# A batch norm with three attention gates: row sums, column taps and the last image's scaled halves rearranged

## The chip, the cores and the metric

The kernel runs on one core of a Trainium2 chip. The metric is the time of one execution on the device in microseconds (us); the median of several runs counts, and lower is better.

A core has five engines that run in parallel, each through a queue of its own in program order: PE (TensorE, matmuls, with its weight loads as PEld), DVE (VectorE), ACT (ScalarE), POOL (GpSimd) and SP (SyncE, which here issues the large transfers). They meet in semaphores: an instruction adds to one when it ends, and another engine's queue waits until the count is reached. SBUF is the working memory of 128 partitions, PSUM the memory that TensorE writes.

## The reference

`x` has the shape (16, 256, 128, 128): images N, channels C, rows H, columns W, all in float32.

```python
mean = x.mean(axis=(0, 2, 3)); var = x.var(axis=(0, 2, 3))
x_norm = (x - mean) * rsqrt(var + 1e-5) * bn_w + bn_b
def zpool(z): return stack([z.max(axis=1), z.mean(axis=1)], axis=1)
def gate(z, w, b): return sigmoid(conv7x7(zpool(z), w, b))
o1 = gate over the rows swapped with the channels * x_norm      # pools over H
o2 = gate over the columns swapped with the channels * x_norm   # pools over W
o3 = gate(x_norm, wS, bS) * x_norm                              # pools over C
out = x + gamma * (o1 + o2 + o3) / 3
```

The mean and variance go over all images, so `x` is read once for them (phase 1), and again for the output (phase 2).

## The kernel before, in words

**Phase 1** (`sweep1` on every engine, lines 483 to 505 on POOL, 584 to 609 on ACT, 768 to 805 on DVE, 907 to 958 on PE) goes image by image over 16 tiles of 8 rows, each 128 partitions by 2 channel halves by 1024 pixels. The whole image lies in SBUF, and SP loads a tile of the next image as soon as all four engines have used that of this one (lines 313 to 324). For each half of a tile:

- ACT squares it and sums the squares (L590), 32 instructions per image.
- DVE keeps the maximum over rows of the signed tile in PSUM (L776 for the first tile, L780 for the others), and L800 reduces it at the image's end. It writes `hmax_raw`; ACT makes `hmax` of it (L599).
- PE transposes every row of 128 columns and so sums over H into `conv_ps` (L915).
- The sums along W have two ways. For the tiles in `FOLDED` (12 of 16) POOL adds the left half of each row to the right half (L493), folds again (L496), for every fourth of them once more (L500), and DVE reduces the rest into `wsum` (L792). For the tiles in `GROUP` (1, 5, 9, 13) PE transposes strided columns into `turn_ps` (`group_w`, 16 matmuls), and ACT copies two such tiles at a time to SBUF (L595, after the squares of tiles 7 and 15).

At the image's end PE sums the copies into `csum_ps` with a mask as the second operand (L936, two matmul records per tile), waits for `pools_ready` (ACT's `hmax`), transposes `hmax` and then `wsum` into the same bank, and signals `pools_turned`. ACT waits for that, copies the three pools (L605, L606), sends them to DRAM (L609), waits until its copies are written (`pools_out`) and goes on with the next image's squares. DVE waits for `pools_turned` ahead of the next image's first reduction into `wsum` (L786). POOL adds the row sums to a total (`add_h`, L426) ahead of its third fold. A fold waits until the fold two before it has been reduced (`fold_used`).

**Phase 2** goes image by image, last one first loaded, through 32 steps; step `s` scales unit `s` (half of a tile) of this image and pools unit `s + 26`, some of it already of the next. ACT normalises a unit into `normed` (L633) and writes a scaled half into one of two places in `scaled` (L689, free once the unit two before it is used up). PE builds the summed gates of a unit in one of two PSUM places (`spread`, L1127). DVE reduces pairs of normed units by maxima (L854, L864) and multiplies gates by scaled halves (L881, `gate_unit`); for steps 1, 5, 15, 19 and 23 POOL multiplies instead (L539). POOL adds the product to the image (L545, `add_x`), SP stores it and reloads the place with the next image.

In steps 11, 12 and 13 POOL also makes a pooled map each of the next image (`normalise_pool`, L513 and L516). PE convolves the first of them with 14 column taps of two matmul records each in the steps of `H_CONV` (14 to 19; `conv_h`, L1012), at the end of the step, behind that step's `spread` of unit `s + 1`. The first of these waits for all three maps (`z_pooled`).

In **the last image** nothing is pooled any more after step 6. From step `TAIL` = 12 on two of four scaled halves lie in `normed`, so that four places are used in turn, and DVE does the addition itself for every third unit (`DVE_ADDS`, L899).

The lines that the change touches, printed with what calls them:

Of the kernel before, what the change touches and what calls it, by code (L numbers as in the profile page):

```python
# [12 lines left out]
TAPS = 7  # L13
# [3 lines left out]
def triple_gate_kernel(nc, x, bn_w, bn_b, w_h, b_h, w_w, b_w, w_s, b_s, gamma, out):  # L17
# [39 lines left out]
    IDENTS = 11  # L57
    GROUP = (1, 5, 9, 13)
    FOLDED = [k for k in range(TILES) if k not in GROUP]
    GROUPED = UNITS // len(GROUP)  # L60
    WIDE = TPX // P
# [24 lines left out]
    POOLS_BACK, POOLS = min(S_MAX) + 1, range(11, 14)  # L86
    H_CONV = {14 + n: range(2 * TAPS * n // 6, 2 * TAPS * (n + 1) // 6) for n in range(6)}
    H_SIGMOID = max(H_CONV) + 1
# [4 lines left out]

    TAIL = 12
    DVE_ADDS = range(TAIL, 2 * TILES, 3)
    assert TAIL % 4 == 0 and TAIL > UNITS - LEAD

    with ExitStack() as ctx:
# [39 lines left out]
        folded2 = fold2.rearrange("p b (f r w) -> p b f r w", f=HALVES, w=W // 4)  # L138
        grouped = normed[:, 0, 1, :].rearrange("p (t c) -> p t c", c=C)
        h_total = normed[:, 1, 1, TPX - C:TPX]  # L140
# [48 lines left out]
        grouped_out = sem("grouped_out")  # L189
        masked = sem("masked")  # L190
        h_added = sem("h_added")
        fold_used = sem("fold_used")
# [59 lines left out]
        def scaled_unit(s, last):  # L252

            if last and s >= TAIL and s % 4 >= 2:
                return normed[:, 0, s % 2, :]
            return scaled[:, s % 2, :]
# [25 lines left out]
        def folds(n, i):  # L282

            return n * len(FOLDED) + i

        def third(i):

            return i % 4 == 3

        def thirds(n, i):  # L290
            return n * (len(FOLDED) // 4) + i // 4

# [100 lines left out]
        def _(pool):  # L393
# [83 lines left out]
            def sweep1(n, first=False):  # L477

                for i, k in enumerate(FOLDED):
# [90 lines left out]
        def _(act):  # L570
# [13 lines left out]
            def sweep1(n, first=False):  # L584
                for k in range(TILES):
                    act.wait_ge(loaded[k], 16 * (n + 1))
                    for f in range(HALVES):
                        if not (first and k == 0 and f == 0):
                            act.wait_ge(squared, tile(n, k) * HALVES + f)
                        act.activation(square_junk, image[:, k, f, :], ACT.Square, bias=col(SHIFT, f),  # L590
                                       accum_out=squares[:, n, k, f:f + 1]).then_inc(squared, 1)
                    if k in (GROUP[1] + 2, GROUP[3] + 2):
                        half = int(k > GROUP[2])
                        act.wait_ge(w_grouped, GROUPED * (n * len(GROUP) + 2 * half + 2))
                        act.activation(grouped[:, 2 * half:2 * half + 2].rearrange("p t c -> p (t c)"),  # L595
                                       turn_ps[:, half, :], ACT.Identity).then_inc(grouped_out, 1)
                act.wait_ge(h_maxed, n + 1)
# [155 lines left out]
        def _(dve):  # L753
# [14 lines left out]
            def sweep1(n, first=False):  # L768
                for k in range(TILES):
# [140 lines left out]
        def _(pe):  # L910
# [7 lines left out]
            def sweep1(n, first=False):  # L918
# [15 lines left out]
                for t, k in enumerate(GROUP):  # L934
                    pe.wait_ge(grouped_out, 2 * n + t // 2 + 1)
                    pe.matmul(csum_ps[:, C:2 * C], row_mask[:, MASK_AT - k * ROWS:MASK_AT - k * ROWS + P], grouped[:, t],  # L936
                              start=t == 0, stop=False, skip_group_check=True)
                pe.wait_ge(pools_ready, n + 1)
                pe.wait_ge(fold_used, folds(n + 1, 0))
                for f in range(HALVES):  # L940
                    turn(csum_ps[:, f * P:(f + 1) * P], hmax[:, f], start=False)
                for f in range(HALVES):
                    last = turn(csum_ps[:, C + f * P:C + (f + 1) * P], wsum[:, f], start=False)
                last.then_inc(pools_turned, 1)

            def group_w(n, k, first=False):

                t = GROUP.index(k)
                if not first and t % 2 == 0:
                    pe.wait_ge(grouped_out, 2 * (n - 1) + t // 2 + 1)  # L950
                    pe.wait_ge(bands_ready, FLIPS)
                for f in range(HALVES):
                    at = t % 2 * C + f * P
                    for w in range(WIDE):
                        last = turn(turn_ps[:, t // 2, at:at + P], image[:, k, f, w::WIDE],
                                    start=t % 2 == 0 and f == 0 and w == 0, stop=w == WIDE - 1)
                last.then_inc(w_grouped, GROUPED)

# [244 lines left out]
```

## Time and profile before

| | us |
|---|---|
| median of 3 runs | 2582.8 |
| lowest and highest | 2582.32, 2585.59 |
| the profiled execution's own time | 2578.75 |
| its span, first to last instruction | 2577.0 |

The span falls into phase 1 (to about 830 us), a filling stage in which the last image is pooled (to about 890 us), 15 images of about 106 us each in phase 2, and the last image's end (from about 2510 us). A view by windows gives the busy time of each engine in a stretch, a timeline the instructions in order of time, and the waits by whom an engine waited for. A row's idle time is that of the engine just before the instruction, with the instruction that released it; on POOL and PE successive instructions overlap a little, so starts are the better measure of a step.

### The profile page before, as it was taken

The numbers are of one execution on the slowest core, as the hardware profiler recorded it, in microseconds if no ns is written. First come the engines' busy times: TensorE is split into PE (matmuls) and PEld (weight loads), VectorE is DVE, ScalarE is ACT, GpSimd is POOL, SyncE is SP. The second block draws the span as 40 slices with busy tenths as digits, with TensorE's granted clock in tenths as the row PEclk, the third lists the DMA queues.
The fourth block names the chain that finished last, engine by engine and source line by source line (L and its number), as shares of the span: only waits on it lengthen the run. The fifth ranks groups of instructions, "written<-read, shape, count | busy, mean of one in ns | idle before, by whom it ended". The sixth has DMA issues, their size and how long they took to land.

```text
span 2577.0 us, 57264 instructions
## 1 busy us (share of the span) xinstructions
PE 1933.6 (75%) x20056; PEld 1360.1 (53%) x20056; DVE 2444.1 (95%) x1747; ACT 2092.2 (81%) x2538; POOL 2259.0 (88%) x1287
## 2 busy tenths in 40 slices
PE   6788788878877767777777677777677777777774
PEld 5788778878877434344444444444344444434441
DVE  7899999999998999999999999999999999999997
ACT  6788888888887688888888888888888888888774
POOL 8899999999997598988889889888898998988887
PEclk9889889889887787778677787777878767777775
DMA  9999999999990099999999999999999999999985
GB/s 336 409 399 363 355 329 357 353 340 348 354 355 18 18 323 329 320 318 325 321 325 323 320 323 320 319 318 320 317 324 328 327 323 324 323 313 330 310 308 217
DMA packets 254637, 810.74 MB, mean 315 GB/s; under 512 B 48378, under 2 KB 59940, under 8 KB 254500
## 3 DMA queue, kind: packets, MB, share of 16 engines
q1 hardware_dynamic: 251096, 802.33, 88.9%
q10 hardware_dynamic: 3404, 6.30, 0.6%
q8 instruction: 121, 1.98, 0.3%
q14 instruction: 16, 0.13, 0.0%
HBM read 532.19 MB, written 276.34 MB: 314 GB/s over the span
## 4 chain that ended last, share of the span: by engine, by line
issue 33%; POOL 28%; DMA 19%; ACT 8%; DVE 4%; PE 3%; SPq 2%; ACTq 1%; POOLq 1%; DVEq 0%
POOL image L545 21%; DMA out<-image 16%; ACT normed L590 6%; POOL gates_sb L539 4%; DMA image<-in_x 3%; PE csum_ps L936 1%; DVE wmax L854 1%; SPq L378 1%; DVE cmax_b L864 1%; DVE scaled L881 1%; ACTq L590 1%; POOL scaled L493 1%; POOL gate_ws L528 1%; POOL z_h L513 1%; POOL ws_parts L525 1%
## 5 line engine op out<-in xcount | busy, mean ns | idle before, releaser
L545 POOL TENSOR_TENSOR image<-image,scaled 128x1024 f32<-128x1024 f32 x424 | 999.7, 2366 | 180.0 <-DVE scaled L881 179.2
L633 ACT ACTIVATE normed<-image,small 128x1024 f32<-128x1024 f32 x512 | 631.6, 1235 | 150.8 <-DMA image<-in_x 107.1
L689 ACT ACTIVATE scaled<-image,small 128x1024 f32<-128x1024 f32 x502 | 620.4, 1236 | 125.0 <-POOL image L545 122.3
L590 ACT ACTIVATE normed<-image,small 128x1024 f32<-128x1024 f32 x512 | 589.3, 1151 | 75.7 <-issue 15.5
L854 DVE TENSOR_REDUCE wmax<-normed 128x16 f32<-128x2048 f32 x256 | 581.1, 2270 | 21.2 <-ACT normed L633 20.4
L864 DVE TRANSPOSE_TENSOR_REDUCE cmax_b<-normed 128x64 f32<-128x2048 f32 x256 | 588.9, 2301 | 0.0
L780 DVE SCALAR_TENSOR_TENSOR gates_ps<-image,small,gates_ps 128x1024 f32<-128x1024 f32 x480 | 587.1, 1280 | 0.0
L1003 PE MATMUL csum_ps<-normed,mean_strip 128*32 128x128 f32 x8192 | 419.0, 339 | 196.9 <-ACT normed L633 180.3
L881 DVE TENSOR_TENSOR scaled<-gates_ps,scaled 128x1024 f32<-128x1024 f32 x427 | 512.5, 1201 | 33.4 <-PE gates_ps L1127 17.4
L915 PE MATMUL conv_ps<-ident,image 128*128 128x128 f32 x4096 | 488.1, 282 | 26.0 <-ACT normed L606 14.7
L915 PEld LDWEIGHTS conv_ps<-ident,image 128*128 128x128 f32 x4096 | 474.9, 147 | 33.0 <-issue 27.5
L493 POOL TENSOR_TENSOR scaled<-image 128x1024 f32<-128x1024 f32 x192 | 456.9, 2380 | 19.2 <-DVE wmax L792 12.8
L1003 PEld LDWEIGHTS csum_ps<-normed,mean_strip 128*32 128x32 f32 x8192 | 244.3, 130 | 421.5 <-ACT normed L633 325.9
L1127 PE MATMUL gates_ps<-pix,gw_stack 54*128 54x512 bf16 (+2 forms) x1024 | 398.3, 479 | 71.5 <-DMA pix<-via_s 33.2
L496 POOL TENSOR_TENSOR cmax_b<-scaled 128x512 f32<-128x512 f32 x192 | 247.5, 1289 | 15.0
L545 POOL TENSOR_TENSOR image<-image,gates_sb 128x1024 f32<-128x1024 f32 x75 | 178.3, 2377 | 5.9
L1127 PEld LDWEIGHTS gates_ps<-pix,gw_stack 54*128 54x128 bf16 (+2 forms) x1024 | 61.5, 100 | 223.0 <-issue 130.7
L539 POOL TENSOR_TENSOR gates_sb<-gates_sb,scaled 128x1024 f32<-128x1024 f32 x75 | 177.4, 2365 | 0.0
L1012 PE MATMUL conv_ps<-z_h,bands 128*128 128x256 f32 x448 | 140.3, 448 | 42.2 <-POOL z_w L516 42.2
L792 DVE TENSOR_REDUCE wmax<-cmax_b 128x16 f32<-128x512 f32 x192 | 117.5, 612 | 51.6 <-POOL cmax_b L496 27.3
L1012 PE MATMUL conv_ps<-z_w,bands 128*64 128x128 f32 (+1 forms) x1792 | 149.0, 323 | 4.9 <-ACT gate_h_col L704 4.9
L1012 PEld LDWEIGHTS conv_ps<-z_w,bands 128*64 128x64 f32 (+1 forms) x1792 | 123.0, 165 | 49.2 <-issue 49.2
(113 smaller groups left out, 1664.5 us busy)
## 6 DMA issues: line engine op xcount, KB each, us to landing
image<-in_x SPq DMA_DIRECT2D x256, 1024.0 KB, 7.5
out<-image SPq DMA_DIRECT2D x512, 512.0 KB, 5.2
image<-in_x SPq DMA_DIRECT2D x480, 512.0 KB, 5.0
kept_pools<-normed ACTq DMA_DIRECT2D x16, 384.0 KB, 3.8
z_h<-kept_pools SPq DMA_DIRECT2D x32, 128.0 KB, 3.7
pix<-via_s SPq DMA_DIRECT2D x240, 12.0 KB
bands<-via_lines SPq DMA_DIRECT2D x1, 2688.0 KB, 11.8
z_w<-kept_pools SPq DMA_DIRECT2D x16, 128.0 KB, 4.8
```

Of the source, the lines that this page charges most:

```text
L493: pool.tensor_tensor(folded[:, b], px[:, :, :, 0:W // 2], px[:, :, :, W // 2:W], ALU.add).then_inc(fold_ready, 2 * HALVES if k - 1 in GROU ...
L545: pool.tensor_tensor(image[:, r, f, :], image[:, r, f, :], product, ALU.add).then_inc(added, 1)
L590: act.activation(square_junk, image[:, k, f, :], ACT.Square, bias=col(SHIFT, f), accum_out=squares[:, n, k, f:f + 1]).then_inc(squared, 1)
L633: act.activation(normed[:, k % 2, f, :], image[:, k, f, :], ACT.Identity, scale=col(A, f), bias=col(D, f)).then_inc(normed_ready, 1)
L689: act.activation(scaled_unit(s, last), image[:, r, f, :], ACT.Identity, scale=col(A3, f), bias=col(D3, f)).then_inc(scaled_ready, 1)
L780: op = dve.scalar_tensor_tensor(out=gates_ps[:, f, :], in0=image[:, k, f, :], scalar=col(SIGN, f), in1=gates_ps[:, f, :], op0=ALU.mult, op ...
L854: dve.tensor_reduce(wmax[:, :, k * ROWS:(k + 1) * ROWS], normed[:, k % 2].rearrange("p f (r w) -> p f r w", w=W), AX.X, ALU.max).then_inc( ...
L864: dve.tensor_reduce(cmax_b[:, :, :, :, k * QUADS:(k + 1) * QUADS].rearrange("p f b r q -> p f q r b"), normed[:, k % 2].rearrange("p f (q ...
L881: dve.tensor_tensor(unit_px, gates_ps[:, f, :], unit_px, ALU.mult).then_inc(gated, 1)
L915: return pe.matmul(dst, src, ident[:, :], start=start, stop=stop, is_transpose=True, skip_group_check=True)
L1003: last = pe.matmul(csum_ps[group, 0:W], window, normed[:, k % 2, f, px:px + W], start=(at == 0 and f == 0), stop=(f == HALVES - 1), tile_p ...
L1127: last = pe.matmul(gates_ps[:, f, q * QPX:(q + 1) * QPX], gw_stack[0:rows, g, f * P:(f + 1) * P], pix[0:rows, g % 2, px:px + QPX], start=F ...
```

## The change

Three parts, independent of each other.

1. Phase 1. `GROUP` has five tiles (1, 4, 7, 10, 13), so that `FOLDED` has 11; ACT copies them in three portions (tiles 1 and 4 after the squares of tile 5, 7 and 10 after 11, 13 after 15), the fifth through a reused place of `turn_ps` into a free part of `gates_sb`. Every second fold, the first and the last among them, has the third step. As 11 is odd, the first fold of an image waits until the last fold of the image before has been reduced. PE transposes `wsum` ahead of its wait for `pools_ready` and signals `w_turned`, for which DVE waits in place of `pools_turned`; `hmax` is transposed after that wait. `add_h` stands ahead of POOL's fifth fold in place of the third.
2. Phase 2. The column taps go into steps 15 to 19: 2, 3, 3, 3, 3 taps in place of 2, 2, 3, 2, 2, 3 in steps 14 to 19.
3. Last image. `TAIL` is 8 in place of 12, six places are used in turn (four in `normed`, two in `scaled`), and DVE adds units 9, 13, 17, 21, 25 and 29 in place of 12, 15, 18, 21, 24, 27 and 30.

```diff
-    GROUP = (1, 5, 9, 13)
+    GROUP = (1, 4, 7, 10, 13)
...
-    GROUPED = UNITS // len(GROUP)
+    GROUPED = (8, 6, 6, 6, 6)
+    COPIES = {GROUP[1] + 1: (0, 1), GROUP[3] + 1: (2, 3), GROUP[4] + 2: (4,)}
...
-    H_CONV = {14 + n: range(2 * TAPS * n // 6, 2 * TAPS * (n + 1) // 6) for n in range(6)}
+    H_CONV = {15 + n: range(2 * TAPS * n // 5, 2 * TAPS * (n + 1) // 5) for n in range(5)}
...
-    TAIL = 12
-    DVE_ADDS = range(TAIL, 2 * TILES, 3)
+    TAIL, TAIL_SLOTS = 8, 6
+    DVE_ADDS = range(TAIL + 1, 2 * TILES, 4)
...
-        grouped = normed[:, 0, 1, :].rearrange("p (t c) -> p t c", c=C)
+        grouped = [normed[:, 0, 1, t * C:(t + 1) * C] for t in range(4)] + [gates_sb[:, C:2 * C]]
...
-            if last and s >= TAIL and s % 4 >= 2:
-                return normed[:, 0, s % 2, :]
+            slot = (s - TAIL) % TAIL_SLOTS
+            if last and s >= TAIL and slot < 4:
+                return normed[:, slot // 2, slot % 2, :]
...
-            return i % 4 == 3
+            return i % 2 == 0
...
-                    if not first and i == 2:
+                    if not first and i == 4:
                         add_h(n - 1)
...
-                        pool.wait_ge(fold_used, folds(n, i) - 1)
+                        pool.wait_ge(fold_used, folds(n, i) - (i > 0))
...
-                    if k in (GROUP[1] + 2, GROUP[3] + 2):
-                        half = int(k > GROUP[2])
-                        act.wait_ge(w_grouped, GROUPED * (n * len(GROUP) + 2 * half + 2))
-                        act.activation(grouped[:, 2 * half:2 * half + 2].rearrange("p t c -> p (t c)"),
-                                       turn_ps[:, half, :], ACT.Identity).then_inc(grouped_out, 1)
+                    if k in COPIES:
+                        first_t, last_t = COPIES[k][0], COPIES[k][-1]
+                        act.wait_ge(w_grouped, n * UNITS + sum(GROUPED[:last_t + 1]))
+                        to = grouped[4] if first_t == 4 else normed[:, 0, 1, first_t * C:(last_t + 1) * C]
+                        act.activation(to, turn_ps[:, first_t // 2 % 2, 0:len(COPIES[k]) * C], ACT.Identity
+                                       ).then_inc(grouped_out, 1)
...
-                before = s - 4 if last and s >= TAIL + 4 else s - 2
-                if last and s in (TAIL + 2, TAIL + 3):
+                before = s - TAIL_SLOTS if last and s >= TAIL + 4 else s - 2
+                if last and TAIL <= s < TAIL + 4:
...
-                        dve.wait_ge(pools_turned, n)
+                        dve.wait_ge(w_turned, n)
...
-                    pe.wait_ge(grouped_out, 2 * n + t // 2 + 1)
+                    pe.wait_ge(grouped_out, len(COPIES) * n + t // 2 + 1)
...
-                pe.wait_ge(pools_ready, n + 1)
                 pe.wait_ge(fold_used, folds(n + 1, 0))
                 for f in range(HALVES):
-                    turn(csum_ps[:, f * P:(f + 1) * P], hmax[:, f], start=False)
+                    last = turn(csum_ps[:, C + f * P:C + (f + 1) * P], wsum[:, f], start=False)
+                last.then_inc(w_turned, 1)
+                pe.wait_ge(pools_ready, n + 1)
                 for f in range(HALVES):
-                    last = turn(csum_ps[:, C + f * P:C + (f + 1) * P], wsum[:, f], start=False)
+                    last = turn(csum_ps[:, f * P:(f + 1) * P], hmax[:, f], start=False)
                 last.then_inc(pools_turned, 1)
...
-                if not first and t % 2 == 0:
-                    pe.wait_ge(grouped_out, 2 * (n - 1) + t // 2 + 1)
+                if not first and t == 0:
+                    pe.wait_ge(grouped_out, len(COPIES) * n)
                     pe.wait_ge(bands_ready, FLIPS)
+                if t == 4:
+                    pe.wait_ge(grouped_out, len(COPIES) * n + 1)
```

## Rows read from the trace of the kernel before

**Rows 1.** Page, part 1: busy us, share of span and count of each engine

```profile
PE 1933.6 (75%) x20056; PEld 1360.1 (53%) x20056; DVE 2444.1 (95%) x1747; ACT 2092.2 (81%) x2538; POOL 2259.0 (88%) x1287
```

**Rows 2.** Windows: bounds and length us; busy us and count by engine; clock; DMA; GB/s

```profile
114.20:170.70 56.50, 40.92 (x345) 39.18 (x343) 47.02 (x48) 48.46 (x81) 46.56 (x29) 0.93 1.03 410
269.60:319.00 49.40, 41.29 (x332) 40.00 (x332) 46.96 (x47) 42.07 (x71) 46.40 (x29) 0.88 0.94 347
1850.70:1956.50 105.80, 75.89 (x915) 42.58 (x914) 103.46 (x62) 87.77 (x89) 94.01 (x50) 0.79 0.96 323
```

**Rows 3.** Waits, 200 to 800 us: waiting line <- releaser: total us, times, longest

```profile
ACT normed L605 <- PE csum_ps L915: 29.2, 12, 2.4
```

**Rows 4.** Timeline, ScalarE, one image's end: start us, us, operation, [idle before <- releaser]

```profile
371.49 0.58 ACT L595 ACTIVATE normed<-turn_ps 128x512 f32<-128x512 f32 x1
371.97 0.68 ACT L599 ACTIVATE normed<-normed,small 128x128 f32<-128x128 f32 x2
375.08 0.38 ACT L605 ACTIVATE normed<-conv_ps 128x256 f32<-128x256 f32 x1 [2.43 <-PE csum_ps L915]
377.06 1.15 ACT L590 ACTIVATE normed<-image,small 128x1024 f32<-128x1024 f32 x1 [1.10 <-issue]
...
420.87 0.58 ACT L595 ACTIVATE normed<-turn_ps 128x512 f32<-128x512 f32 x1
```

**Rows 5.** Timeline, TensorE, at the same end of an image

```profile
372.12 2.07 PE L936 MATMUL csum_ps<-normed,gates_sb 128*128 128x256 f32 x4 [9.25 <-ACT normed L595]
373.99 0.63 PE L915 MATMUL csum_ps<-ident,normed 128*128 128x128 f32 x2
374.42 0.63 PE L915 MATMUL csum_ps<-ident,wmax 128*128 128x128 f32 x2
```

**Rows 6.** Timeline, VectorE, at the same end of an image

```profile
368.42 2.34 DVE L800 TENSOR_REDUCE normed<-gates_ps 128x128 f32<-128x1024 f32 x2
...
375.19 0.69 DVE L792 TENSOR_REDUCE wmax<-cmax_b 128x16 f32<-128x512 f32 x1 [1.84 <-PE csum_ps L915]
```

**Rows 7.** Timeline, ScalarE, squares beside a copy in the middle of an image

```profile
397.54 1.15 ACT L590 ACTIVATE normed<-image,small 128x1024 f32<-128x1024 f32 x1
...
401.97 1.15 ACT L590 ACTIVATE normed<-image,small 128x1024 f32<-128x1024 f32 x1 [0.21 <-ACT normed L590]
```

**Rows 8.** Timeline, GpSimd, folds of the first image, rows of 35 to 66 us

```profile
35.03 2.37 POOL L493 TENSOR_TENSOR scaled<-image 128x1024 f32<-128x1024 f32 x1
...
38.72 2.38 POOL L493 TENSOR_TENSOR scaled<-image 128x1024 f32<-128x1024 f32 x1
...
65.36 0.73 POOL L500 TENSOR_TENSOR cmax_b<-cmax_b 128x256 f32<-128x256 f32 x1
```

**Rows 9.** Waits, 880 to 2460 us, columns as in rows 3

```profile
PE conv_ps L1012 <- POOL z_w L516: 42.2, 15, 3.7
...
DVE scaled L881 <- PE gates_ps L1127: 14.4, 15, 1.1
```

**Rows 10.** Timeline, VectorE, units 16 and 18 of one image

```profile
1369.75 1.23 DVE L881 TENSOR_TENSOR scaled<-gates_ps,scaled 128x1024 f32<-128x1024 f32 x1 [1.13 <-PE gates_ps L1127]
...
1376.44 1.20 DVE L881 TENSOR_TENSOR scaled<-gates_ps,scaled 128x1024 f32<-128x1024 f32 x1
```

**Rows 11.** Timeline, ScalarE, scaled half of unit 18 of that image

```profile
1375.07 1.24 ACT L689 ACTIVATE scaled<-image,small 128x1024 f32<-128x1024 f32 x1 [2.42 <-POOL image L545]
```

**Rows 12.** Timeline, TensorE, three column taps of that image

```profile
1379.15 1.46 PE L1012 MATMUL conv_ps<-z_h,bands 128*128 128x256 f32 x6
```

**Rows 13.** Timeline, GpSimd, additions of the last image

```profile
2538.03 4.65 POOL L545 TENSOR_TENSOR image<-image,scaled 128x1024 f32<-128x1024 f32 x2 [2.30 <-DVE scaled L881]
...
2571.53 2.34 POOL L545 TENSOR_TENSOR image<-image,normed 128x1024 f32<-128x1024 f32 x1 [2.30 <-DVE normed L881]
```

**Rows 14.** Timeline, VectorE, additions of the last image

```profile
2528.29 1.22 DVE L899 TENSOR_TENSOR image<-image,scaled 128x1024 f32<-128x1024 f32 x1
...
2540.34 3.43 DVE L899 TENSOR_TENSOR image<-image,normed 128x1024 f32<-128x1024 f32 x1
```

More of the change, by code:

```diff
@@ L57, in triple_gate_kernel @@
     IDENTS = 11
-    GROUP = (1, 5, 9, 13)
+    GROUP = (1, 4, 7, 10, 13)
     FOLDED = [k for k in range(TILES) if k not in GROUP]
-    GROUPED = UNITS // len(GROUP)
+    GROUPED = (8, 6, 6, 6, 6)
+    COPIES = {GROUP[1] + 1: (0, 1), GROUP[3] + 1: (2, 3), GROUP[4] + 2: (4,)}
+    assert sum(GROUPED) == UNITS
     WIDE = TPX // P
@@ L91, in triple_gate_kernel @@
     assert max(STACK_NEW) < UNITS and min(POOLS) > min(S_MAX) and min(EARLY) > max(SIGMOID) - UNITS
-    TAIL = 12
-    DVE_ADDS = range(TAIL, 2 * TILES, 3)
-    assert TAIL % 4 == 0 and TAIL > UNITS - LEAD
+    TAIL, TAIL_SLOTS = 8, 6
+    DVE_ADDS = range(TAIL + 1, 2 * TILES, 4)
+    assert TAIL % 2 == 0 and TAIL > UNITS - LEAD + 1
     with ExitStack() as ctx:
@@ L190, in triple_gate_kernel @@
         masked = sem("masked")
+        w_turned = sem("w_turned")
         h_added = sem("h_added")
@@ L286, in third @@
         def third(i):
-            return i % 4 == 3
+            return i % 2 == 0
         def thirds(n, i):
-            return n * (len(FOLDED) // 4) + i // 4
+            return n * ((len(FOLDED) + 1) // 2) + (i + 1) // 2
         OUT_ROWS = {UP: slice(0, H // 2), LOW: slice(H // 2, H)}
@@ L934, in sweep1 @@
                 for t, k in enumerate(GROUP):
-                    pe.wait_ge(grouped_out, 2 * n + t // 2 + 1)
-                    pe.matmul(csum_ps[:, C:2 * C], row_mask[:, MASK_AT - k * ROWS:MASK_AT - k * ROWS + P], grouped[:, t],
+                    pe.wait_ge(grouped_out, len(COPIES) * n + t // 2 + 1)
+                    pe.matmul(csum_ps[:, C:2 * C], row_mask[:, MASK_AT - k * ROWS:MASK_AT - k * ROWS + P], grouped[t],
                               start=t == 0, stop=False, skip_group_check=True)
-                pe.wait_ge(pools_ready, n + 1)
                 pe.wait_ge(fold_used, folds(n + 1, 0))
                 for f in range(HALVES):
-                    turn(csum_ps[:, f * P:(f + 1) * P], hmax[:, f], start=False)
+                    last = turn(csum_ps[:, C + f * P:C + (f + 1) * P], wsum[:, f], start=False)
+                last.then_inc(w_turned, 1)
+                pe.wait_ge(pools_ready, n + 1)
                 for f in range(HALVES):
-                    last = turn(csum_ps[:, C + f * P:C + (f + 1) * P], wsum[:, f], start=False)
+                    last = turn(csum_ps[:, f * P:(f + 1) * P], hmax[:, f], start=False)
                 last.then_inc(pools_turned, 1)
@@ L954, in group_w @@
                     for w in range(WIDE):
-                        last = turn(turn_ps[:, t // 2, at:at + P], image[:, k, f, w::WIDE],
+                        last = turn(turn_ps[:, t // 2 % 2, at:at + P], image[:, k, f, w::WIDE],
                                     start=t % 2 == 0 and f == 0 and w == 0, stop=w == WIDE - 1)
-                last.then_inc(w_grouped, GROUPED)
+                last.then_inc(w_grouped, GROUPED[t])
             sweep1(0, True)
```

## The prediction

> **What bounds the kernel now.** The page comes first: DVE is busy for 95% of the span, POOL 88%, ACT 81%, PE 75% [rows 1]. An average over stages says little, so the next view is the windows by stage [rows 2]. Three things are to be seen there. In phase 1 an image takes 49.40 us and DVE is busy for 46.96 of it; in phase 2 an image takes 105.8 us and DVE is busy for 103.46. An early stretch moved 410 GB/s, the later images of phase 1 only 347: memory is not what sets their period. An image has 16.8 MB, 41 us at the higher rate.
>
> The waits name the bound of phase 1. ACT, whose busy time looks small, waits only at an image's end, for PE, by 2.43 us each time (29.2 us over 12 images [rows 3]). The timeline shows a closed loop: last square done at 371.49, next image's first square at 377.06, last square of that image done at 420.87 [rows 4]. That is 5.57 us of tail and 43.81 us of squares without a gap, together 49.38: the period. So one microsecond off the tail is one off each image, until another engine's loop is longer.
>
> Phase 2 has no such single loop; there the question is what is late next.
>
> **Part 1, the tail of an image.** Before: the copy of two tiles starts at 371.49, PE's selecting matmuls at 372.12, four of them until 373.99 (0.47 each), two transposes in 0.43, two more ending 0.63 later, and ACT goes on at 375.08 [rows 4, 5]. From there to the next square are 1.98 us, unchanged. After: the last portion is one tile; a 128x256 copy from PSUM took 0.38 [rows 4]. PE starts 0.05 behind it, as before, with two selecting matmuls (0.94), `wsum` (0.43), `hmax` (0.63), and ACT needs 0.03 to start: 0.38 + 0.05 + 0.94 + 0.43 + 0.63 + 0.03 = 2.46 in place of 3.59. That saves 1.13 us.
>
> I take nothing for the reordering itself. ACT's maxima copies are done 0.28 + 0.68 = 0.96 after the squares, if they follow the shorter copy as they followed the longer; PE gets to `hmax` only at 1.80. DVE's own maxima ended at 370.76, before ACT's squares [rows 6]. Nobody waits for the maxima; the gain comes from four selecting matmuls becoming two. DVE is released 0.6 us ahead of ACT, but DVE is not the loop.
>
> Against this stands a third copy. With one copy amid them three squares took 4.43 us, from 397.54 to 401.97 [rows 7]; without, one takes 1.365 (20.48 us for the 15 starts from 377.06 to 397.54 [rows 4, 7]), three 4.10. A copy costs 0.33. Net 1.13 - 0.33 = 0.80 us per image, 15 images: 12.0 us.
>
> What must cover the rest: PE gets a fifth group of 16 transposes, under 2 us beside 41 busy of 49.4 [rows 2], in a stage where it finishes each image 9.25 us ahead of ACT [rows 5]. POOL loses a fold of 3.69 us and gains three third steps. In the first image eight folds, two with a third step, took 35.03 to 66.09, so a third step is (31.06 - 8 x 3.69) / 2 = 0.77 [rows 8]. After: 11 x 3.69 + 6 x 0.77 + 0.7 for `add_h` = 45.9 us per image, 2.7 below the new period of 48.6. Within that, POOL's first fold now waits for DVE's last reduction of the image before, and DVE has 48.6 - 46.96 = 1.6 us or more to spare. I cost both at nothing, and keep it as a rival. The moved `add_h` waits for the same release of ACT at a place that POOL reaches some 8 us later, so it stops waiting; 0.
>
> In the first image POOL is the bound, since it has constants to build: ACT waits there for DVE, and DVE for POOL's last folds. Seven folds are left of those eight, four with a third step: 28.9 us, 2.1 less. The maxima are waited for here, and the two transposes that left that place took 0.43. So 2.5 us. Phase 1 in sum: **14.5 us**. Bounds: 11 (copies dearer, a PE start later) to 16.
>
> **Part 2, the column taps.** Once per image PE waits for the third pooled map, 42.2 us over 15 images, and once per image DVE waits for PE, 14.4 us [rows 9]. This is one event: DVE waits 1.13 us for unit 16's gates, because PE stands at the taps ahead of that `spread` [rows 10]. A step later the map is there and this wait goes. What is late next? Unit 18. Its scaled half is written by ACT from 1375.07, after 2.42 us of waiting for POOL's addition of unit 16, and ends at 1376.31 [rows 11]; DVE multiplied at 1376.44 [rows 10]. So DVE can gain 0.07 there, not 1.13, and the rest becomes a wait for POOL, which here works through three maps and an on-POOL unit without a pause. 15 images by 0.07: **1 us**. Bounds: 0 to 14.4. PE's load per step does not pass what it had: three taps took 1.46 us [rows 12] and stood in two of the six steps, now in four in a row, in steps of 3.3 us. If they were late, the next `spread` would be; I cost that at nothing, since the PE stall of 2.8 us ahead of them is gone.
>
> **Part 3, the last image.** Before, three units take one cycle: two additions on POOL, 4.65 us, and 2.30 of waiting for DVE, 6.95 in all [rows 13]. DVE's addition takes 1.22 us where POOL is idle or just ending, and 3.43 where POOL adds at the same time [rows 14]: they exclude each other. After, with six places, four units take one cycle. If DVE gets in between two of POOL's additions, a cycle is 3 x 2.32 + 1.1 = 8.1 us, 2.03 per unit in place of 2.32, over 18 units: 5 us. If POOL keeps on until it has no product left, DVE's addition and the gate behind it (1.2) follow: 9.3 us, 2.32 per unit, gain 0. Where both stood ready, at 2540.34, POOL's second addition went first: the pair from 2538.03 is unbroken, and DVE's addition beside it took 3.43 [rows 13, 14]. That speaks for the lower end, the six places for the upper; I take **2 us**. The Trainium skill (SBUF — State Buffer, section "SBUF: two separate sides") says that a VectorE operation with two SBUF inputs and a GpSimd operation that reads SBUF take a shared pair of ports as an exclusive lock, held for the whole instruction. The 3.43 beside 1.22 agree; by that rule the tail could also go the POOL-keeps way above, gain 0.
>
> **Sum.** 14.5 + 1 + 2 = 17.5 us. The rows are of an execution of 2578.75 us (span 2577.0), which would become 2561.3. The median of the runs, 2582.8, is 4.05 above it; from there 2565.3 us.
>
> **Rivals.**
> 1. *DVE's wait comes back in full.* If additions run ahead of DVE in more images than the one read, all 14.4 us [rows 9] count in place of 1: 2582.8 - 14.5 - 14.4 - 2 = 2551.9. For it: DVE's busy share of phase 2 [rows 2]. Against it: the 2.42 us for POOL ahead of unit 18 [rows 11]. Chance 0.10.
> 2. *DVE and POOL hold phase 1's period.* DVE needs 46.96 of 49.4 and waits 1.84 at the image's end [rows 2, 6]. If its waits for POOL grow by what it gains, the period stays, and only the first image and the tail count: 2582.8 - 2.5 - 1 - 2 = 2577.3. Against it: POOL's 45.9 and the shorter reductions. Chance 0.07.
> 3. *Slower: the first fold's new wait.* POOL can no longer run a fold ahead over the image's end. It has 2.7 us to spare; a wait for DVE beyond that lengthens the image. It decides against the whole change from 2.7 + 0.8 + some 0.4 = 3.9 us on. Were DVE two tiles behind there, 2 x 2.47 + 0.7, the wait would be 5.6, the period 48.6 + 2.9 = 51.5: 15 x 2.1 = 31 longer, less 2.5 + 1 + 2: 2608. Against it: DVE reaches its last maxima 3 us ahead of ACT [rows 4, 6]. Chance 0.04.
> That the shorter tail is not there at all (PE's two matmuls taking as long as four) is part of the second.
>
> **How the numbers follow.** The forecast has 0.79, its own range 2560 to 2572: phase 1 from 11 to 16, phase 2 from 0 to 4, the end from 0 to 5, and a median that moves by some 2 us. To hold eight in ten with rivals at both sides, I give 2554 to 2574. About 0.2%, 5 us, is what a measurement of this kernel can tell from no change, so faster means below 2577.6. Forecast, first rival and a third of the second lie there: 0.91; the rest of the second: 0.05; slower: 0.04.
>
> **What would show it.** Right: ACT's wait for PE at an image's end near 1.5 us in place of 2.43, a period near 48.6, three copies per image; no wait of DVE for PE at unit 16, and one of about 1 us for ACT's scaled half at unit 18; phase 2 images still near 106 us. Wrong: a period of 49.4 with DVE or POOL without gaps; phase 2 images a microsecond shorter; POOL waiting over 3 us ahead of an image's first fold.

## The result, and the profile after

The changed kernel took 2554.2 us (median of 4 runs, 2546.18 to 2558.82) beside 2582.6 for the kernel before in the same session: a ratio of 0.9889, 95% interval 0.9858 to 0.9919. That is 28.4 us less, by the interval 21 to 37. The forecast had 17.5 less. The profiled execution of the changed kernel took 2558.8 us, the longest of the four, with a span of 2557.1.

First the page and the windows, columns as in [rows 1, 2]: the whole span, two images of phase 1, one of phase 2.

```profile
PE 1981.3 (77%) x20344; PEld 1405.9 (55%) x20344; DVE 2415.5 (94%) x1730; ACT 2094.3 (82%) x2554; POOL 2242.4 (88%) x1304
```

```profile
267.00:315.50 48.50, 43.83 (x350) 42.61 (x350) 45.49 (x46) 42.22 (x72) 45.06 (x30) 0.89 0.94 357
362.00:410.50 48.50, 43.51 (x350) 42.30 (x350) 45.70 (x47) 42.21 (x72) 45.25 (x30) 0.89 0.95 357
...
1872.96:1981.41 108.45, 78.62 (x912) 44.31 (x912) 103.93 (x62) 87.90 (x89) 94.10 (x50) 0.76 0.94 313
```

The busy shares hardly move. DVE and POOL are still below the period of phase 1, by some 3 us each, and the images of phase 2 are no shorter: from one image's pooled maps on POOL (L516 before, L520 after) to the next's the mean is 106.3 us before and 106.7 after; the one shown is among the longest.

The stages tell more. Three starts cut a profiled execution in three: phase 1 ends with its last copy of the pools (L606 before, L611 after), the last image begins with its last `cmax` reduction on DVE (L864 or L869), and then comes the end of the span.

| stage, us | before | after | difference |
|---|---|---|---|
| phase 1, to its last copy of the pools | 819.87 | 796.75 | -23.1 |
| from there to the last `cmax` | 1688.4 | 1694.3 | +5.9 |
| from there to the end | 68.74 | 66.1 | -2.6 |

The +5.9 of the middle lies within the spread of that stage, which the table of the experiments shows.

Phase 1 gave 23.1 us where the forecast had 14.5. Split by images: the first image's copy starts at 68.82 in place of 71.27, 2.45 less (forecast 2.5); the period from the first to the second image's end is 0.7 shorter; the 14 periods behind that take 671.6 in place of 691.6, 20.0 less, where the forecast had 11.2 (14 x 0.80).

Those periods come in two lengths: 48.41 to 48.54 us in six cases, 47.57 to 47.58 in eight. Two image ends show the two kinds. TensorE first, columns as in [rows 5]:

```profile
311.19 1.89 PE L941 MATMUL csum_ps<-normed,gates_sb 128*128 128x256 f32 x8
316.72 0.70 PE L941 MATMUL csum_ps<-gates_sb 128*128 128x256 f32 x2 [3.64 <-ACT gates_sb L600]
317.25 0.38 PE L920 MATMUL csum_ps<-ident,wmax 128*128 128x128 f32 x2
317.47 0.38 PE L920 MATMUL csum_ps<-ident,normed 128*128 128x128 f32 x2
...
357.21 1.89 PE L941 MATMUL csum_ps<-normed,gates_sb 128*128 128x256 f32 x8
364.29 1.22 PE L941 MATMUL csum_ps<-gates_sb 128*128 128x256 f32 x2 [5.18 <-ACT gates_sb L600]
365.30 0.64 PE L920 MATMUL csum_ps<-ident,wmax 128*128 128x128 f32 x2
365.73 0.63 PE L920 MATMUL csum_ps<-ident,normed 128*128 128x128 f32 x2
```

Then ScalarE at the same two ends, columns as in [rows 4]:

```profile
316.30 0.36 ACT L600 ACTIVATE gates_sb<-turn_ps 128x256 f32<-128x256 f32 x1
...
317.89 0.38 ACT L610 ACTIVATE normed<-conv_ps 128x256 f32<-128x256 f32 x1 [0.64 <-PE csum_ps L920]
...
363.87 0.36 ACT L600 ACTIVATE gates_sb<-turn_ps 128x256 f32<-128x256 f32 x1
...
366.40 0.38 ACT L610 ACTIVATE normed<-conv_ps 128x256 f32<-128x256 f32 x1 [1.58 <-PE csum_ps L920]
```

The end at 363.87 is the one that was forecast: from the copy's start to ACT's next 2.53 us (forecast 2.46), the wait for PE 1.58 (forecast near 1.5), the period 48.5 (forecast 48.6). At 316.30 the same work takes 1.59 us. The order, the instructions and the releasers are the same; each matmul and transpose takes about half. The windows of those stretches give the reason in the third column from the end, the granted clock:

```profile
364.20:366.20 2.00, 1.91 (x6) 1.39 (x6) 0.12 (x1) 0.62 (x3) 1.92 (x2) 0.50 0.97 395
316.70:317.70 1.00, 0.98 (x6) 0.80 (x6) 0.00 (x0) 0.55 (x2) 1.00 (x1) 1.00 0.95 332
```

One end ran at 1.2 GHz, the other at 2.4. In the kernel before all ends behind the first were of the slow kind: the same windows view has 0.50 for the end of [rows 5].

```profile
372.10:374.90 2.80, 2.78 (x8) 2.05 (x8) 1.25 (x2) 0.55 (x2) 2.72 (x2) 0.50 1.05 395
```

Ahead of that end PE had nothing to do for 9.25 us [rows 5]; with a fifth group of transposes and a shorter last portion it is 3.64 and 5.18 above. In this trace the eight fast ends follow idle times of 3.64 to 3.99 us, the other seven 4.43 to 6.08. The Trainium skill (TensorE: Matmul & The Clock Gate, section "Part 1: The HAM clock gate (the "warmup" mystery)") gives the engine's clock an idle state at half and a busy state at full rate; the 0.50 and 1.00 here agree.

The waits of phase 1 (200 to 800 us, columns as in [rows 3]) show who pays:

```profile
ACT normed L610 <- PE csum_ps L920: 13.1, 13, 1.6
PE conv_ps L920 <- ACT normed L611: 12.6, 12, 1.1
POOL normed L430 <- ACT normed L611: 9.8, 1, 9.8
...
```

ACT's wait for PE fell from 29.2 us in 12 ends to 13.1 in 13. The moved `add_h` waits for ACT once in all, at the end of phase 1, in place of every image.

Phase 2. Waits of 860 to 2430 us, then VectorE's units 16 to 18 of one image, in the columns of [rows 9, 10]:

```profile
DVE scaled L886 <- ACT scaled L694: 22.3, 43, 2.1
...
DVE scaled L886 <- PE gates_ps L1135: 2.9, 3, 1.6
...
PE conv_ps L1020 <- POOL z_w L520: 1.0, 3, 0.4
```

```profile
1347.78 1.23 DVE L886 TENSOR_TENSOR scaled<-gates_ps,scaled 128x1024 f32<-128x1024 f32 x1 [0.64 <-ACT scaled L694]
1351.11 1.21 DVE L886 TENSOR_TENSOR scaled<-gates_ps,scaled 128x1024 f32<-128x1024 f32 x1
1354.89 1.22 DVE L886 TENSOR_TENSOR scaled<-gates_ps,scaled 128x1024 f32<-128x1024 f32 x1 [0.34 <-ACT scaled L694]
```

PE's wait for the maps is all but gone (42.2 to 1.0), and so is DVE's for PE (14.4 to 2.9). In their place DVE waits for ACT's scaled halves, in this image 0.64 us at unit 16 and 0.34 at unit 18: 0.98 together where it was 1.13. Over all images nothing is left of the gain. In the kernel before DVE's wait for the scaled halves was (880 to 2460 us)

```profile
DVE scaled L881 <- ACT scaled L689: 10.1, 17, 1.7
```

so that the two waits sum to 14.4 + 10.1 = 24.5 us before and 2.9 + 22.3 = 25.2 after.

The last image, GpSimd's and then VectorE's rows, columns as in [rows 13, 14]:

```profile
2503.13 1.60 POOL L529 TENSOR_TENSOR ws_parts<-gate_ws,ws_parts 128x192 bf16<-128x192 f32 x1
...
2517.61 7.97 POOL L549 TENSOR_TENSOR image<-image,normed 128x1024 f32<-128x1024 f32 x3 [2.30 <-DVE normed L886]
2525.55 4.67 POOL L549 TENSOR_TENSOR image<-image,scaled 128x1024 f32<-128x1024 f32 x2
2530.17 7.96 POOL L549 TENSOR_TENSOR image<-image,normed 128x1024 f32<-128x1024 f32 x3
```

```profile
2503.11 1.22 DVE L904 TENSOR_TENSOR image<-image,normed 128x1024 f32<-128x1024 f32 x1
...
2529.30 2.00 DVE L904 TENSOR_TENSOR image<-image,normed 128x1024 f32<-128x1024 f32 x1
2537.29 1.94 DVE L904 TENSOR_TENSOR image<-image,scaled 128x1024 f32<-128x1024 f32 x1
```

From DVE's addition at 2529.30 to its next at 2537.29 four units pass in 7.99 us, and three of POOL's additions with one of DVE's among them take 7.96: 2.00 per unit in place of 2.32, the better of the two cycles that the forecast weighed (8.1 and 9.3). At the start something is lost: POOL's split for the next gates (L529, 2503.13) stands beside DVE's first addition (2503.11) and takes 1.60 us.

### The profile page after: what moved, and what is told of

Read it like the earlier page. It is cut to its first block, busy times and chain, and to the rows that moved or that the text cites. A ratio compares the mean times of both kernels' runs of the same rounds, so it can differ in the third digit from the quotient of the medians.

```text
span 2557.1 us, 57799 instructions
## 1 busy us (share of the span) xinstructions
PE 1981.3 (77%) x20344; PEld 1405.9 (55%) x20344; DVE 2415.5 (94%) x1730; ACT 2094.3 (82%) x2554; POOL 2242.4 (88%) x1304
## 4 chain that ended last, share of the span: by engine, by line
issue 32%; POOL 28%; DMA 21%; ACT 8%; DVE 3%; SPq 3%; PE 2%; ACTq 1%; POOLq 1%; DVEq 0%
POOL image L549 21%; DMA out<-image 17%; ACT normed L594 6%; DMA image<-in_x 4%; POOL gates_sb L543 3%; SPq L382 1%; DVE wmax L859 1%; DVE cmax_b L869 1%; ACTq L594 1%; DVE scaled L886 1%; POOL ws_parts L529 1%; POOL z_h L517 1%; POOL gate_ws L532 1%; POOL scaled L497 1%; PE csum_ps L941 1%
## 5 line engine op out<-in xcount | busy, mean ns | idle before, releaser
L549 POOL TENSOR_TENSOR image<-image,scaled 128x1024 f32<-128x1024 f32 x419 | 988.5, 2367 | 177.9 <-DVE scaled L886 177.2
L694 ACT ACTIVATE scaled<-image,small 128x1024 f32<-128x1024 f32 x496 | 613.0, 1236 | 117.5 <-POOL image L549 114.0
L869 DVE TRANSPOSE_TENSOR_REDUCE cmax_b<-normed 128x64 f32<-128x2048 f32 x256 | 589.1, 2301 | 0.0
L920 PE MATMUL conv_ps<-ident,image 128*128 128x128 f32 x4096 | 499.1, 285 | 24.8 <-ACT normed L611 14.7
L920 PEld LDWEIGHTS conv_ps<-ident,image 128*128 128x128 f32 x4096 | 484.0, 148 | 30.3 <-issue 26.3
L1135 PE MATMUL gates_ps<-pix,gw_stack 54*128 54x512 bf16 (+2 forms) x1024 | 405.1, 487 | 78.6 <-DMA pix<-via_s 54.1
L497 POOL TENSOR_TENSOR scaled<-image 128x1024 f32<-128x1024 f32 x176 | 418.6, 2378 | 32.5 <-DVE wmax L797 26.5
L500 POOL TENSOR_TENSOR cmax_b<-scaled 128x512 f32<-128x512 f32 x176 | 227.4, 1292 | 13.8
L1020 PE MATMUL conv_ps<-z_w,bands 128*64 128x128 f32 (+1 forms) x1792 | 155.8, 333 | 5.9 <-ACT gate_h_col L709 5.8
L920 PE MATMUL turn_ps<-ident,image 128*128 128x128 f32 x1280 | 155.4, 275 | 0.0
L920 PEld LDWEIGHTS turn_ps<-ident,image 128*128 128x128 f32 x1280 | 148.6, 191 | 0.0
```

Of the source, the lines that this page charges most:

```text
L497: pool.tensor_tensor(folded[:, b], px[:, :, :, 0:W // 2], px[:, :, :, W // 2:W], ALU.add).then_inc(fold_ready, 2 * HALVES if k - 1 in GROU ...
L549: pool.tensor_tensor(image[:, r, f, :], image[:, r, f, :], product, ALU.add).then_inc(added, 1)
L694: act.activation(scaled_unit(s, last), image[:, r, f, :], ACT.Identity, scale=col(A3, f), bias=col(D3, f)).then_inc(scaled_ready, 1)
L869: dve.tensor_reduce(cmax_b[:, :, :, :, k * QUADS:(k + 1) * QUADS].rearrange("p f b r q -> p f q r b"), normed[:, k % 2].rearrange("p f (q ...
L920: return pe.matmul(dst, src, ident[:, :], start=start, stop=stop, is_transpose=True, skip_group_check=True)
L1135: last = pe.matmul(gates_ps[:, f, q * QPX:(q + 1) * QPX], gw_stack[0:rows, g, f * P:(f + 1) * P], pix[0:rows, g % 2, px:px + QPX], start=F ...
```

## The experiments

Each kernel left one profiled execution, cut into the three stages as above; ratios are to the kernel before in the same session (medians of it 2581.6, 2579.3 and 2579.1).

| run | median | ratio, 95% interval | phase 1 | middle | last image |
|---|---|---|---|---|---|
| before | | | 819.9 | 1688.4 | 68.7 |
| after | 2554.2 | 0.9889, 0.9858 to 0.9919 | 796.8 | 1694.3 | 66.1 |
| e1_phase1 | 2555.7 | 0.9895, 0.9877 to 0.9913 | 794.6 | 1693.9 | 67.8 |
| e2_taps | 2580.3 | 0.9992, 0.9982 to 1.0002 | 820.5 | 1689.7 | 69.9 |
| e3_last | 2578.5 | 0.9994, 0.9982 to 1.0007 | 819.5 | 1694.7 | 65.0 |
| e4_no_taps | 2554.0 | 0.9887, 0.987 to 0.9904 | 797.4 | 1689.4 | 65.5 |
| e5_before_warm | 2566.0 | 0.994, 0.9921 to 0.9958 | 806.4 | 1693.0 | 67.6 |
| e6_after_warm | 2547.5 | 0.9876, 0.9856 to 0.9896 | 793.2 | 1687.4 | 64.9 |
| e7_order | 2579.3 | 1.0004, 0.9988 to 1.0019 | 820.3 | 1690.1 | 67.6 |
| e9_add13 | 2553.4 | 0.9898, 0.988 to 0.9916 | 794.6 | 1689.4 | 64.3 |
| e10_onpool | 2547.0 | 0.9863, 0.9841 to 0.9886 | 794.5 | 1690.8 | 64.8 |
| e11_pool_warm | 2550.7 | 0.9889, 0.9871 to 0.9906 | 793.9 | 1685.8 | 66.1 |
| e12_pool_warm40 | 2551.0 | 0.9892, 0.9873 to 0.9911 | 792.7 | 1688.9 | 64.9 |
| e13_all | 2549.9 | 0.9877, 0.9859 to 0.9896 | 793.8 | 1695.4 | 64.0 |

The first and the last stage repeat well among kernels that have the same code there. The middle lies between 1685.8 and 1695.4 whatever was edited, so a single execution of a kernel cannot tell a change of a few us in it.

### Which part gave the time

The phase 1 part alone (the changed kernel with the old taps and the old last image), then the taps alone, the last image alone, and the changed kernel without the taps:

```diff
e1_phase1, against the changed kernel
-    H_CONV = {15 + n: range(2 * TAPS * n // 5, 2 * TAPS * (n + 1) // 5) for n in range(5)}
+    H_CONV = {14 + n: range(2 * TAPS * n // 6, 2 * TAPS * (n + 1) // 6) for n in range(6)}
-    TAIL, TAIL_SLOTS = 8, 6
-    DVE_ADDS = range(TAIL + 1, 2 * TILES, 4)
+    TAIL = 12
+    DVE_ADDS = range(TAIL, 2 * TILES, 3)
...
e2_taps, against the kernel before
-    H_CONV = {14 + n: range(2 * TAPS * n // 6, 2 * TAPS * (n + 1) // 6) for n in range(6)}
+    H_CONV = {15 + n: range(2 * TAPS * n // 5, 2 * TAPS * (n + 1) // 5) for n in range(5)}
e3_last, against the kernel before
-    TAIL = 12
-    DVE_ADDS = range(TAIL, 2 * TILES, 3)
+    TAIL, TAIL_SLOTS = 8, 6
+    DVE_ADDS = range(TAIL + 1, 2 * TILES, 4)
...
e4_no_taps, against the changed kernel
-    H_CONV = {15 + n: range(2 * TAPS * n // 5, 2 * TAPS * (n + 1) // 5) for n in range(5)}
+    H_CONV = {14 + n: range(2 * TAPS * n // 6, 2 * TAPS * (n + 1) // 6) for n in range(6)}
```

Expected of the phase 1 part alone:

> Part 1 alone. My theory: the surplus over the forecast lies in phase 1 and comes from TensorE's clock at the image's end, so phase 1 alone gives about 23 us (14.5 as worked out, and 0.95 for each of some 9 ends that run at the full clock): some 2559 against 2582, a last pooled copy near 797 us in place of 820. Rival: phase 1 gives 14.5 and the rest comes from phase 2: some 2568.

Of the taps alone:

> Part 2 alone. My theory: VectorE's wait of 1.1 us at unit 16 becomes waits for ScalarE's scaled halves at units 16 and 18 that sum to 1.0, so 0 to 3 us, within 0.1%. Rival: the 14.4 us of waiting come back, 0.55% faster.

Of the last image alone:

> Part 3 alone. My theory: 2 to 3 us from the last maxima to the end (68.7 before), made of a cycle of 8.0 us for four units less some 1.9 us lost where VectorE's first addition holds up GpSimd's split of the gates. Rival: additions alternate without that loss, 4 to 5 us; or the cycle is no shorter, 0.

Of the changed kernel without the taps:

> The changed kernel without part 2. My theory: as fast as the changed kernel (28 us below before, give or take 3), since the taps are worth 0 to 3 us. Rival that the taps are worth more once phase 1 and the end are shorter, or cost: over 5 us away from the changed kernel.

Measured: the phase 1 part alone has a ratio of 0.9895, 27 us (22 to 32) by itself, and its phase 1 ends 25 us earlier than before; 11 of its 15 ends behind the first are of the fast kind, one of them 0.1 us longer than the rest. The taps alone change the time by -2 us, interval -4.6 to +0.5; DVE's two waits sum to 24.6 us there (2.8 for PE and 21.8 for the scaled halves), where they were 24.5. Without the taps the changed kernel is as fast as with them (0.9887 beside 0.9889). The last image alone changes the time by -1.5 us (-4.6 to +1.8), and its stage of the trace by -3.7. So all that the times can tell comes from phase 1; for each of the two other parts the interval holds zero and ends at 4.6 us, 0.18%.

### The order of the transposes alone

The kernel before with `wsum` transposed ahead of the wait for the maxima, DVE waiting for `w_turned`, and nothing else:

```diff
-                pe.wait_ge(pools_ready, n + 1)
                 pe.wait_ge(fold_used, folds(n + 1, 0))
...
+                last.then_inc(w_turned, 1)
+                pe.wait_ge(pools_ready, n + 1)
...
-                        dve.wait_ge(pools_turned, n)
+                        dve.wait_ge(w_turned, n)
```

> The kernel before with the reordering alone: row sums transposed ahead of the wait for the maxima, and VectorE waiting for them alone; four tiles as before. My theory: nobody waits for the maxima, so ScalarE's wait stays 2.43 us and the time stays within 0.1%; VectorE is released 0.4 us earlier for nothing. Rival: the reordering is part of the gain, 0.4 us an image, 6 us.

Measured: ratio 1.0004 (0.9988 to 1.0019), the distance from `hmax` copy to pooled copy 3.39 to 3.40 at all ends behind the first, as before. The maxima are not what PE waits for there. Only the first image, where they are, ends 0.33 us earlier (70.94 beside 71.27).

### Is it the clock of TensorE at the image's end

The kernel before, with 56 unread transposes of the identity into a bank that is free there, in front of PE's wait for the image's last copy. They fill PE's idle time and change nothing else:

```diff
                 for t, k in enumerate(GROUP):
+                    if t == 2:
+                        for i in range(56):
+                            turn(turn_ps[:, 0, 0:P], ident[:, :])
                     pe.wait_ge(grouped_out, 2 * n + t // 2 + 1)
```

> The kernel before, with 56 extra transposes of the identity into a free bank of PSUM on TensorE, ahead of its wait for an image's last copy; they fill most of the 9.25 us for which it stood idle, and nothing reads them. My theory (clock): the selecting matmuls and transposes of the image's end run at the full clock, 0.23 and 0.22 in place of 0.47 and 0.43, so an image's end is 1.3 to 1.5 us shorter, 20 us in all: some 2562. Rival (the end is bound by semaphores and ScalarE, not by the clock): no change.

Measured: 0.994 (0.9921 to 0.9958), 15.5 us less, though PE has more to do. Phase 1 ends 13.5 us earlier. TensorE's rows at one end of it:

```profile
408.41 1.03 PE L939 MATMUL csum_ps<-normed,gates_sb 128*128 128x256 f32 x4
409.28 6.28 PE L915 MATMUL turn_ps<-ident 128*128 128x128 f32 x56
416.77 1.13 PE L939 MATMUL csum_ps<-normed,gates_sb 128*128 128x256 f32 x4 [1.21 <-ACT normed L595]
417.73 0.38 PE L915 MATMUL csum_ps<-ident,normed 128*128 128x128 f32 x2
417.95 0.38 PE L915 MATMUL csum_ps<-ident,wmax 128*128 128x128 f32 x2
```

The windows view of this end has the granted clock at 1.00, where the kernel before had 0.50:

```profile
416.70:418.20 1.50, 1.43 (x8) 1.18 (x8) 1.29 (x2) 0.59 (x3) 1.50 (x1) 1.00 0.94 377
```

The four matmuls that took 2.07 us in [rows 5] take 1.13, and the period is 48.04 in place of 49.40 where the end is of this kind. Seven of the 15 ends behind the first are. In five more the clock changed within the end (2.37 to 2.99 us from the copy to ACT's next, beside 2.23 and 3.59), and three still had 2.07 to 2.08 and a period of 49.4: that is why 13.5 us came and not the 20 expected. It is the same kind of gain as at the changed kernel's fast ends, made without the change: the clock is its cause.

The same in the changed kernel, 24 transposes in front of the wait for the fifth copy:

```diff
                 for t, k in enumerate(GROUP):
+                    if t == 4:
+                        for i in range(24):
+                            turn(turn_ps[:, 1, 0:P], ident[:, :])
                     pe.wait_ge(grouped_out, len(COPIES) * n + t // 2 + 1)
```

> The changed kernel with 24 such transposes ahead of the wait for the fifth copy. My theory: all 15 ends run at the full clock in place of 9 or so, 0.95 us each: 5 to 6 us below the changed kernel, a period of 47.6 us in every image. Rival: ends stay as they are, no change.

Measured: 12 of 15 ends at the full clock, three at the lower; phase 1 ends at 793.2, where the five executions with the new phase 1 and no transposes (after, e1, e4, e9 and e10 of the table) have 794.5 to 797.4. The time, 0.9876, lies within the changed kernel's interval. Two ends of this run:

```profile
211.19 2.78 PE L920 MATMUL turn_ps<-ident 128*128 128x128 f32 x24
217.98 1.22 PE L944 MATMUL csum_ps<-gates_sb 128*128 128x256 f32 x2 [4.00 <-ACT gates_sb L600]
...
307.32 2.78 PE L920 MATMUL turn_ps<-ident 128*128 128x128 f32 x24
314.07 0.70 PE L944 MATMUL csum_ps<-gates_sb 128*128 128x256 f32 x2 [3.97 <-ACT gates_sb L600]
```

The idle time ahead of the slow end is 4.00 and of the fast one 3.97. Its length alone does not decide here. Without transposes, length and clock do go together: of the 75 ends behind the first in those five executions, 46 ran at the full clock or nearly so behind 3.63 to 4.02 us of idle time, 23 at half behind 4.63 to 6.11, and in six, behind 4.08 to 4.43, the clock changed within the end.

### What else could be had

GpSimd's later three gates of an image two steps later, since DVE's wait had moved to scaled halves that wait for POOL:

```diff
-    ON_POOL = (1, 5, 15, 19, 23)
+    ON_POOL = (1, 5, 17, 21, 25)
```

> The changed kernel with GpSimd's own units at steps 1, 5, 17, 21 and 25 in place of 1, 5, 15, 19 and 23. My theory: GpSimd's run of three maps and unit 15 sets units 16 and 18; with unit 15 taken out of it the waits there (0.68 and 0.33) go, and phase 2 gains up to 1 us an image, 5 to 15 us, unless they come back further on. Rival: transfers set the period of phase 2, no change.

Measured: 0.9863 (0.9841 to 0.9886), the lowest median of the study, yet its interval overlaps the changed kernel's. DVE's waits in phase 2 for ACT's scaled halves fall from 22.3 to 12.4 us, those for PE rise from 2.9 to 6.4; its middle stage took 1690.8, amid the spread. Two runs were to say whether this adds to the transposes, and how many of these it takes.

```diff
e11_pool_warm and e12_pool_warm40, against the changed kernel
-    ON_POOL = (1, 5, 15, 19, 23)
+    ON_POOL = (1, 5, 17, 21, 25)
...
+                    if t == 4:
+                        for i in range(24):
+                            turn(turn_ps[:, 1, 0:P], ident[:, :])
(40 in place of 24 in the second)
```

> The changed kernel with GpSimd's later three gates at units 17, 21 and 25 in place of 15, 19 and 23, and with 24 unread transposes on TensorE in front of the wait for the fifth copy of each image of phase 1. Each edit alone came out about 5 to 7 us below the changed kernel. Theory (they act in different phases: the transposes on the ends of phase 1's images, the places of the gates on phase 2): they add, so the last pooled copy ends at 793 to 794 us and the time is about 2540 to 2545. Rival (what they gave was the difference from run to run, phase 1 being all but warm already): the time is 2547 to 2554, no better than either alone.

> As the run before it, with 40 unread transposes in place of 24. With 24, 12 of 15 ends had the copy 1.60 us behind the last maxima and 3 had 2.54. Theory (what is left of the ends at the lower clock comes from TensorE's idle time ahead of them): with a longer stretch of transposes 14 or 15 ends are at 1.60, the last pooled copy ends 1.9 to 2.9 us earlier than with 24. Rival (it is not the idle time that sets the clock there, since 3.97 us of it stood ahead of ends of both kinds): again some 3 ends at 2.54, the last copy within 1 us of the run with 24. Should the transposes run past the fifth copy's arrival, the period would grow above 47.6 us instead.

Measured: 0.9889 and 0.9892. The theory that the two edits add fell: with both, the time is the changed kernel's, so the lower medians of the two single edits are not shown to be more than differences between sessions and executions. The theory on the number of transposes fell too. With 40, two of 15 ends stayed at the lower clock, both behind 2.22 us of idle time, as fast ends of that run are too, and phase 1 ended 1.2 us earlier than with 24, under the 1.9 to 2.9 expected.

VectorE's first addition of the last image at unit 13 in place of 9, alone and with all of the above:

```diff
e9_add13, against the changed kernel
-    DVE_ADDS = range(TAIL + 1, 2 * TILES, 4)
+    DVE_ADDS = range(TAIL + 5, 2 * TILES, 4)
```

> The changed kernel with VectorE's first addition of the last image put off from unit 9 to unit 13 (GpSimd adds unit 9's); all else as changed. In the profile of the changed kernel the stretch from the start of the last cmax to the end is 66.1 us, where GpSimd's split of unit 9 takes 1.60 us beside VectorE's addition of 2503.11, in place of 0.55. Theory (the last image loses its start to that collision): the split is back to 0.5 to 0.6 us and the stretch is 1 to 2 us shorter, so the time is 0.0 to 2.5 us below the changed kernel's, about 2552 to 2554. Rival (GpSimd, with one addition more of 2.3 us, is what sets the end): the stretch is 1 to 2.3 us longer, the time about 2555 to 2556.

> As the run with 40 transposes and the moved gates, with VectorE's first addition of the last image at unit 13 too. Theory: the three edits lie in three stages (phase 1, phase 2, the last image) and add, so the time is 0 to 2.5 us below the run without that third edit. Rival (the last image is bound by GpSimd's additions): 1 to 2 us above it.

Measured: 0.9898 and 0.9877, no difference that the times can tell. With the same 40 transposes the second had three ends at the lower clock and one in part, where the run before had two. All four runs with transposes in the new phase 1 end it at 792.7 to 793.9 us, ahead of the five without (794.5 to 797.4); that gain of 2 us in the mean shows in the stage alone. In the trace the last image takes 64.3 and 64.0 us, beside a mean of 65.3 for the seven runs with the new last image and the addition at unit 9 (65.0, 65.5, 64.9, 64.8, 66.1, 66.1 and 64.9). POOL's split, 1.6 us in those seven, is short again:

```profile
2495.52 0.55 POOL L529 TENSOR_TENSOR ws_parts<-gate_ws,ws_parts 128x192 bf16<-128x192 f32 x1
```

So the collision at unit 9 is real and the stage is about a microsecond shorter without it, as the theory had it; the times don't show it. No version here is shown to beat the changed kernel.

## Why the prediction was right or wrong

**The step that failed** is the price of an image's tail in part 1: "two selecting matmuls (0.94), `wsum` (0.43), `hmax` (0.63)". Those durations came from an end at 1.2 GHz [rows 5], and I let every end of the changed kernel run at that clock without saying so. Seven of its 15 ends behind the first did, one of them only in part, and for these the sum holds: 2.53 us against 2.46, a period of 48.5 against 48.6. Eight ran at 2.4 GHz, with a tail of 1.59 and a period of 47.57, 0.94 us less. Eight times 0.94 is 7.5 of the 8.6 us by which phase 1 was under-forecast; the rest is some 0.08 us per image, since a slow end saved 0.89 (49.40 to 48.51) where 0.80 was forecast. Its tail saved 1.06 of the 1.13 forecast, so the third copy cost about 0.17 and not 0.33. The other price stood in the trace of before, ten microseconds ahead of the row I used: there the first four selecting matmuls of the same image are

```profile
361.84 1.03 PE L936 MATMUL csum_ps<-normed,gates_sb 128*128 128x256 f32 x4
```

while the four behind the idle time took 2.07. I had costed the fifth group of transposes as harmless load on PE ("under 2 us beside 41 busy"). With it and the shorter last portion the idle time of 6.6 to 9.4 us ahead of an end became 3.6 to 6.1, and with that the clock often stayed up. That keeping PE busy there brings fast ends is shown by the transposes in the kernel before; that the shorter idle time does it in the changed kernel rests on the 75 ends above, which sort by it. Which end will be fast isn't settled: with transposes 3.97 us of idle time stand ahead of ends of both kinds.

**The bounds** of phase 1, 11 to 16, missed 23.1 for the same reason: nothing in them let PE's own instructions become shorter. The slower end had more attention than the faster.

**The reorder** at nothing: right, 1.0004 alone. **The first image**: 2.5 forecast, 2.45 measured, from 71.27 to 68.82.

**Part 2**: right in mechanism, and 1 us forecast where no gain is shown. The wait for PE at unit 16 went, and DVE waits for ACT's scaled halves instead, as forecast; the forecast had all of it at unit 18, the trace has two thirds at unit 16 already. One image has 1.13 - 0.98 = 0.15 us less, but over all images the waits sum to 25.2 us in place of 24.5, and the part alone measures 2 us with zero inside its interval.

**Part 3**: 2 us forecast, 2.6 in the profiled execution; over all runs 68.3 us (five with the old end) against 65.3, 3.0 less. That the size came near is in part luck: the cycle was that of the upper case, worth 5 us, and the loss at the start, some 1.2 us by the runs with the addition at unit 13, was not in the forecast. Of the two cycles I took a value between because POOL's pair had gone unbroken at 2540.34 [rows 13, 14]. With six places DVE does get in between POOL's additions. The Trainium skill (SBUF — State Buffer, section "SBUF: two separate sides") has a VectorE operation with two SBUF inputs and a GpSimd operation that reads SBUF exclude each other for a whole instruction; the split of 1.60 us beside 0.55 agrees, and so does DVE's addition of 2.00 that starts at 2529.30, while POOL's pair runs to 2530.22. The worse reading that I drew from it, POOL adding on until it has no product left, did not come.

**The rivals.** The first, all of DVE's wait at unit 16 gained, gave 2551.9, near the time that came, and fell all the same: part 2 alone is worth 2 us, 4.6 at most by its interval, not 14.4. A time that fits a rival is no evidence for its mechanism. The second fell, with the period at 47.6 to 48.5. The third fell: POOL waits for DVE ahead of a fold by 1.3 us at most,

```profile
POOL scaled L497 <- DVE wmax L797: 17.7, 16, 1.3
```

far from 3.9 (waits of 200 to 800 us).

**What stays open**: the middle stage differs by up to 10 us between executions, and no edit here explains it; what makes an end slow at equal idle time; and within part 1 the moved `add_h` and the added third folds, which no run has by themselves.

## What to carry to other kernels

A duration on TensorE behind a wait holds the clock of that moment: read the granted clock beside it, look for the same instruction elsewhere in the trace at the other level, and let the bounds hold both prices. An edit that gives an engine more work ahead of a short critical stretch can shorten that stretch. And test a part alone before believing the rival whose time fits.

## What the runs showed that was not expected

Unread transposes made the kernel before 0.6% faster (0.994, 0.9921 to 0.9958), through TensorE's clock. A stretch that held only transposes, but for the last 0.04 us of a matmul, ran at the full clock; this is the windows view of the kernel before with 56 of them, the granted clock again third from the end:

```profile
409.40:415.50 6.10, 6.10 (x57) 5.92 (x55) 6.01 (x7) 5.48 (x10) 5.87 (x5) 1.00 1.00 385
```

In the changed kernel the clock falls within the idle stretch ahead of a slow end (0.86 as the mean from 359.10 to 364.20, with PE idle throughout) and is still at 0.50 for the work behind it. It rises again while PE does nothing but the next image's transposes, from 367.42 on: the mean is 0.50 from 366.40 to 372.00 and 0.94 from 372.00 to 380.00.
